# The early part with W added on VectorE, and the weights rounded, split and late-loaded in pieces of 768 columns instead of 512

### Which function is being tuned?

```python
# x (4, 256, 256); W (256, 256); A (8, 16, 256); Bm (8, 256, 16); 8 experts, the top 2 of each token
def cond(x, W, A, Bm, scalings, idx):              # idx: one adapter for each of the 4 batches
    H = einsum('btd,od->bto', x, W)
    xa = einsum('btd,brd->btr', x, A[idx])
    return H + einsum('btr,bor->bto', xa, Bm[idx]) * scalings[idx][:, None, None]

def ffn(hidden, gate_w, gate_b, w1, b1, w2, b2):
    x = hidden.reshape(-1, 256)
    top_vals, top_idx = top_k(x @ gate_w.T + gate_b, 2)
    routing = softmax(top_vals)
    out = 0
    for e in range(8):
        h = x @ w1[e].T + b1[e]
        x_glu, x_lin = h[:, 0::2], h[:, 1::2]
        y = x_glu * sigmoid(1.702 * x_glu) * (x_lin + 1.0)
        out += (y @ w2[e].T + b2[e]) * sum(routing * (top_idx == e))
    return out

result = x + ffn(cond(x, ...), ...)
```

### Which lines change?

W comes once more, transposed (w_T, 256 KB), by a load of its own ahead of the loads of x. TensorE makes only the adapter's part of an effective weight, two products a batch and one bank each, and no longer transposes W into it; VectorE adds w_T while it moves the result to w_eff (add_w), where ScalarE copied before. TensorE makes all four batches' weights first, projects tile 5 ahead of the ranks, and marks the up-projection's banks after the row numbers. The wait for the pair numbers stands behind the first nine gathers. The scratch tile prob_hot lies on w_T.

A piece of weights has 768 columns (two of them an expert) instead of 512 (three). That sets the size of every rounding, every low part and every late load. VectorE makes four pieces ahead of the loop where it made nine; in the loop it makes two in each step, but one in steps 3 and 4, where it made three in step 0 and two after it. ScalarE has two pieces left for the loop instead of three.

```diff
@@ -44,11 +44,12 @@
 C_W = C_ADAPT + BATCH
 C_A = C_W + KH * H
 C_BT = C_A + H
-PACK = C_BT + H
+C_WT = C_BT + H
+PACK = C_WT + KH * H
 
 W1C, W2C = KH * 2 * I, KH * H
 WC = W1C + W2C
-PIECE = 512
+PIECE = 768
 PIECES = WC // PIECE
 
 
@@ -171,16 +170,21 @@
         gate_b = pack_sb[:, C_GB:C_GB + E]
         own_scal = pack_sb[:, C_SCAL:C_SCAL + 1]
         adapter = pack_sb[:, C_ADAPT:C_ADAPT + BATCH].bitcast(I32)
+        gate_eff = w_eff[:].rearrange("p (b k) c -> p k b c", k=KH)[:, :, :, H:H + E]
         w_nat = pack_sb[:, C_W:C_W + KH * H].rearrange("p (k d) -> p k d", k=KH)
         a_all = pack_sb[:, C_A:C_A + H]
         b_T = pack_sb[:, C_BT:C_BT + H]
+        w_T = pack_sb[:, C_WT:C_WT + KH * H].rearrange("p (k d) -> p k d", k=KH)
+
+
+        prob_hot = pack_sb[:, C_WT:C_WT + NP * E].rearrange("p (n e) -> p n e", n=NP)
 
 
         ps_bg = bank[0][:, 0:E]
         ps_gate = [bank[1][:, 0:BATCH * E], bank[2][:, 0:BATCH * E]]
         GROUP = JT // 2
-        ps_logit = bank[4][:, 0:GROUP * E].rearrange("p (j e) -> p j e", e=E)
-        ps_w = [bank[n][:, 0:H] for n in (5, 6, 7, 3, 5, 6, 7, 3)]
+        ps_logit = bank[3][:, 0:GROUP * E].rearrange("p (j e) -> p j e", e=E)
+        ps_w = [bank[4 + b][:].rearrange("p (k d) -> p k d", k=KH) for b in range(BATCH)]
         ps_h = [bank[(1, 2, 0)[j % 3]][:, 0:H + E] for j in range(JT)]
         ps_rank = bank[3][:, 0:JT * E]
         ps_count = bank[3][:, 64:64 + E]
@@ -257,7 +261,8 @@
 
         @block.sync
         def _(sp):
-            sp.dma_start(pack_sb[:, C_W:PACK], pack[:, C_W:PACK]).then_inc(s_pack[1], 16)
+            sp.dma_start(pack_sb[:, C_W:C_WT], pack[:, C_W:C_WT]).then_inc(s_pack[1], 16)
+            sp.dma_start(pack_sb[:, C_WT:PACK], pack[:, C_WT:PACK]).then_inc(s_pack[2], 16)
             for b in range(BATCH):
                 sp.dma_start(xT_sb[:, b], xT[:, b]).then_inc(s_x[b], 16)
 
@@ -357,7 +362,6 @@
                                         rows[:, i], None).then_inc(s_scatter[i % SCATTERS], 16)
 
             AHEAD = 9
-            pool.wait_ge(s_pairidx, 1)
             pool.wait_ge(s_rowidx, 1)
             pool.wait_ge(s_hstored, 16 * BATCH)
             pool.wait_ge(s_first, 16)
@@ -365,6 +369,7 @@
                 gather(i)
             pool_high(6)
             pool_high(7)
+            pool.wait_ge(s_pairidx, 1)
             for i in range(TILES):
                 scatter(i)
                 if i + AHEAD < TILES:
@@ -389,10 +394,6 @@
                     act.copy(w_hi[:, piece(e, n)], w_raw[:, piece(e, n)]).then_inc(s_whi, 1)
                     done[0] += 1
 
-            def copy_w(n):
-                act.wait_ge(s_weffdone, n + 1)
-                act.copy(w_eff[:, n, 0:H], ps_w[n]).then_inc(s_weff, 1)
-
             def copy_h(j):
                 act.wait_ge(s_hdone, j + 1)
                 if j < GROUP:
@@ -406,24 +407,14 @@
             def copy_and_store_h(b):
                 for j in range(b * JB, (b + 1) * JB):
                     copy_h(j)
-                    if j < (b + 1) * JB - 1:
-                        split_high(1)
                 act.wait_ge(s_hcopied, j + 1)
                 act.dma_start(by_token(h_rows[b * SEQ:(b + 1) * SEQ]),
                               h_sb[:, b * JB:(b + 1) * JB].unsqueeze(1)).then_inc(s_hstored, 16)
                 if b < BATCH - 1:
-                    split_high(1)
-
-            for n in range(4):
-                copy_w(n)
-            copy_and_store_h(0)
-            copy_and_store_h(1)
-            for n in range(4, BATCH * KH):
-                copy_w(n)
-                if n % 2:
-                    split_high(1)
-            copy_and_store_h(2)
-            copy_and_store_h(3)
+                    split_high(2 if b == 1 else 1)
+
+            for b in range(BATCH):
+                copy_and_store_h(b)
             act.wait_ge(s_gap, 2)
             act.activation(prob[:, :, 0], gap[:, 0], ACT.Sigmoid).then_inc(s_prob, 1)
             act.activation(prob[:, :, 1], gap[:, 0], ACT.Sigmoid, scale=-1.0).then_inc(s_prob, 1)
@@ -479,7 +470,7 @@
                     seed(s + 1)
                 if live(s - 1):
                     copy_down(s - 1)
-                if s in (1, 2, 3):
+                if s in (1, 2):
                     split_high(1)
                 if s in TURN_PROB:
                     g = TURN_PROB[s]
@@ -554,6 +545,13 @@
                     2).to_broadcast([P, GROUP * TOPK, E]), ALU.is_equal))
                 dve.tensor_tensor(hot_sum[:, js], hot4[:, js, 0], hot4[:, js, 1], ALU.add).then_inc(s_hot, 1)
 
+            def add_w(b):
+                dve.wait_ge(s_weffdone, b + 1)
+                dve.tensor_tensor(w_eff[:, b * KH:(b + 1) * KH, 0:H], ps_w[b], w_T, ALU.add).then_inc(s_weff, 1)
+
+            dve.wait_ge(s_pack[2], 16)
+            for b in range(BATCH):
+                add_w(b)
             choose(0)
             choose(1)
 
@@ -656,7 +654,7 @@
                     dve.wait_ge(s_low[j // 4], 16)
                     add_pairs(0, j, s_lowsum)
 
-            split_low(3 * PIECES)
+            split_low(2 * PIECES)
             hT_low(0)
             for s in range(TILES + 1):
                 if live(s - 1):
@@ -668,7 +666,7 @@
                     add_low(range(3))
                 if live(s):
                     gate(s)
-                split_low(3 if s == 0 else 2)
+                split_low(1 if s in (3, 4) else 2)
                 if s == 7:
                     ring_waits()
                 if s == 8:
@@ -717,25 +715,20 @@
                 pe.matmul(ps_gate[d], a_all[:, d * P:(d + 1) * P], gate_scaled[:].rearrange("p b e -> p (b e)"),
                           start=False, stop=True).then_inc(s_gdone, 1)
 
-            def effective_w(n):
-                b, d = divmod(n, KH)
+            def effective_w(b):
                 pe.wait_ge(s_bscaled, b + 1)
-                if n >= 4:
-                    pe.wait_ge(s_weff, n - 3)
-                for k in range(KH):
-                    pe.matmul(ps_w[n][:, k * P:(k + 1) * P], w_nat[:, k, d * P:(d + 1) * P], ident[:],
-                              start=k == 0, stop=False, is_transpose=True)
-                pe.matmul(ps_w[n], a_all[:, d * P:(d + 1) * P], b_scaled[:, b], start=False, stop=True
-                          ).then_inc(s_weffdone, 1)
+                for d in range(KH):
+                    last = pe.matmul(ps_w[b][:, d], a_all[:, d * P:(d + 1) * P], b_scaled[:, b], start=True, stop=True)
+                last.then_inc(s_weffdone, 1)
 
             def logits_of(j):
                 pe.wait_ge(s_x[j // JB], 16)
-                product(ps_logit[:, j % GROUP], [(tokens(j, k), gate_eff[:, k, j // JB]) for k in range(KH)])
+                return product(ps_logit[:, j % GROUP], [(tokens(j, k), gate_eff[:, k, j // JB]) for k in range(KH)])
 
             def project(j, columns):
                 b = j // JB
                 pe.wait_ge(s_x[b], 16)
-                pe.wait_ge(s_weff, (b + 1) * KH)
+                pe.wait_ge(s_weff, b + 1)
                 if j >= 3:
                     pe.wait_ge(s_hcopied, j - 2)
                 product(ps_h[j][:, 0:columns], [(tokens(j, k), w_eff[:, b * KH + k, 0:columns]) for k in range(KH)]
@@ -743,7 +736,6 @@
 
             def ranks():
                 pe.wait_ge(s_hot, 2)
-                pe.wait_ge(s_weff, BATCH * KH)
                 marks = hot_sum[:].rearrange("p j e -> p (j e)")
                 pe.matmul(ps_rank, before[:], marks, start=True, stop=False)
                 for d in range(1, JT):
@@ -751,27 +743,18 @@
                 product(ps_count, [(ones[:], hot_sum[:, j]) for j in range(JT)]).then_inc(s_rank, 1)
 
             pe.wait_ge(s_const, CONSTS)
-            for n in range(4):
-                effective_w(n)
+            for b in range(BATCH):
+                effective_w(b)
             pe.wait_ge(s_geff, 2)
             for j in range(GROUP):
                 project(j, H + E)
-            for j in range(GROUP, JT - 1):
-                logits_of(j)
-            pe.wait_ge(s_x[BATCH - 1], 16)
-            product(ps_logit[:, GROUP - 1], [(tokens(JT - 1, k), gate_eff[:, k, BATCH - 1]) for k in range(KH)]
-                    ).then_inc(s_logit, 1)
-            for n in range(4, BATCH * KH):
-                effective_w(n)
+            for j in range(GROUP, JT):
+                last = logits_of(j)
+            last.then_inc(s_logit, 1)
             project(GROUP, H)
+            project(GROUP + 1, H)
             ranks()
-
-
-            for b in range(2):
-                for v in range(2):
-                    last = pe.matmul(ps_up[b][:, v], ones[:], ones[:, 0:1].to_broadcast([P, I]), start=True, stop=True)
-            last.then_inc(s_marked, 1)
-            for j in range(GROUP + 1, JT):
+            for j in range(GROUP + 2, JT):
                 project(j, H)
 
             pe.wait_ge(s_hcopied, 6)
@@ -780,6 +763,13 @@
                 pe.wait_ge(s_rowhot, n + 1)
```

(17 more changed lines are left out.)

### What did one profiled run look like?

One profiled execution on the slowest core, in us unless ns is written; L12 is line 12 of the kernel. 1 busy time (PEld: TensorE's weight loads), 2 busy tenths in 40 slices (PEclk: granted clock), 3 DMA queues, 4 the chain that ended last, 5 costly groups with the idle time before them and its releaser, 6 DMA issues.

```text
span 109.7 us, 2510 instructions
## 1 busy us (share of the span) xinstructions
PE 93.6 (85%) x681; PEld 81.1 (74%) x681; DVE 65.6 (60%) x206; ACT 64.9 (59%) x165; POOL 55.1 (50%) x71
## 2 busy tenths in 40 slices
PE   6999998979959889999799999999999999954000
PEld 2498896843427879898699999999999999933000
DVE  0250069998985968898848256546644444458920
ACT  3135589389713578866577766787777777712000
POOL 7600000000676842697877777777777773441400
PEclk9999999996799999999999999999999999998555
DMA  3999999992158886501366664324334432857890
GB/s 75 261 339 432 417 449 427 398 393 109 27 149 243 247 296 175 163 0 48 102 192 190 191 199 121 106 96 120 97 94 118 108 117 97 262 219 217 312 333 0
DMA packets 8252, 21.77 MB, mean 198 GB/s; under 512 B 1392, under 2 KB 1616, under 8 KB 8112
## 3 DMA queue, kind: packets, MB, share of 16 engines
q1 hardware_dynamic: 5152, 14.16, 36.7%
q0 software_dynamic: 2256, 6.16, 18.6%
q10 hardware_dynamic: 832, 1.29, 3.3%
HBM read 16.50 MB, written 5.11 MB: 197 GB/s over the span
## 4 chain that ended last, share of the span: by engine, by line
PE 51%; DMA 19%; DVE 10%; ACT 5%; issue 4%; SPq 2%; POOL 2%; ACTq 1%; DVEq 0%; POOLq 0%
PE up_banks L802 26%; PE bank L802 14%; DMA w_raw<-in_w 12%; DVE base L649 5%; PE bank L821 4%; DMA h_rows<-big 4%; PE bank L795 4%; DMA rows<-h_rows,row_idx 4%; ACT w_hi L389 3%; POOL rows L348 2%; SPq L262 2%; ACT big L400 1%; DVE top_idx L549 1%; DVE w_lo L509 1%; PE bank L694 1%
## 5 line engine op out<-in xcount | busy, mean ns | idle before, releaser
L348 POOL DMA_INDIRECT rows<-h_rows,row_idx x23 | 23.7, 1030 | 29.3 <-DMA h_rows<-big 22.6
L356 POOL DMA_INDIRECT pair_rows<-rows,pair_idx x23 | 22.6, 982 | 13.1 <-ACT rows L461 7.7
L802 PE MATMUL up_banks<-w_hi,hT_hi 128*128 x92 | 27.9, 304 | 0.8 <-DVE w_lo L509 0.7
L802 PE MATMUL up_banks<-w_hi,hT_lo 128*128 x92 | 25.9, 281 | 0.0
L802 PE MATMUL up_banks<-w_lo,hT_hi 128*128 x92 | 25.8, 281 | 0.0
L802 PEld LDWEIGHTS up_banks<-w_hi,hT_hi 128*128 128x128 f32 x92 | 17.4, 189 | 1.5 <-issue 1.3
L646 DVE TENSOR_TENSOR yT_lo<-bank,yT_hi 128x256 fp32r<-128x256 f32 x23 | 9.7, 421 | 13.6 <-ACT yT_hi L457 13.6
L802 PEld LDWEIGHTS up_banks<-w_lo,hT_hi 128*128 128x128 f32 x92 | 17.4, 190 | 0.0
L802 PEld LDWEIGHTS up_banks<-w_hi,hT_lo 128*128 128x128 f32 x92 | 17.3, 188 | 0.0
L509 DVE TENSOR_TENSOR w_lo<-w_raw,w_hi 128x512 fp32r<-128x512 f32 x24 | 15.9, 714 | 0.4 <-ACT w_hi L389 0.4
L461 ACT COPY rows<-bank 128x256 f32<-128x256 f32 x23 | 8.6, 372 | 12.7 <-PE bank L802 12.7
(11 more groups left out here) (127 smaller groups left out, 153.0 us busy)
## 6 DMA issues: line engine op xcount, KB each, us to landing
w_raw<-in_w SPq DMA_DIRECT2D x5, 768.0 KB, 11.3
w_raw<-in_w SPq DMA_DIRECT2D x9, 256.0 KB, 3.9
b_all<-in_b SPq DMA_DIRECT2D x1, 2048.0 KB, 18.0
big<-in_xT SPq DMA_DIRECT2D x4, 256.0 KB, 6.5
h_rows<-big ACTq DMA_DIRECT2D x4, 256.0 KB, 7.4
base<-in_x SPq DMA_DIRECT2D x4, 256.0 KB, 3.0
big<-pair_rows SPq DMA_DIRECT2D x2, 512.0 KB, 4.9
big<-pair_rows SPq DMA_DIRECT2D x4, 256.0 KB, 3.5
```

The lines of the kernel that those rows point to most:

```text
L348: pool.indirect_dma_start(rows[:, i], None, h_rows[:, :], bass.IndirectOffsetOnAxis(ap=row_idx[:, i:i + 1], axis=0)).then_inc(s_gather[i], 16)
L356: pool.indirect_dma_start(pairs[:, :], bass.IndirectOffsetOnAxis(ap=pair_idx[:, i:i + 1], axis=0), rows[:, i], None).then_inc(s_scatter[i ...
L802: last = pe.matmul(dst, lhsT[:, cut], which[:, bass.ds(weight + k * stride, I)], start=start and k == 0 and n == 0, stop=k == KH - 1 and n ...
```

### How fast was the old version?

| what | value |
|---|---|
| median of 3 runs | 111.59 us (111.58 to 114.14) |
| the profiled execution | 111.56 us, span 109.7 us |
| TensorE (PE) busy | 93.6 us, 85% of the span |
| VectorE (DVE) busy | 65.6 us, 60% |
| ScalarE (ACT) busy | 64.9 us, 59% |
| GpSimd (POOL) busy | 55.1 us, 50% |
| DMA | 21.77 MB, mean 198 GB/s |

### Faster or slower?

Run time went up by 2.6%.

| | kernel before | changed kernel |
|---|---|---|
| median of 10 runs each | 112.78 us (110.47 to 115.36) | 114.44 us (113.19 to 117.91) |
| ratio of the undisturbed runs | | 1.0256, 95% interval 1.0192 to 1.032 |
| profiled execution | 111.56 us, span 109.7 us | 117.51 us, span 115.8 us |

The kernel became 2.6% slower (1.5% by the medians of all ten), and 114.44 us lies above the forecast range of 110.0 to 113.2. Some executions of every kernel here take 1.5% or more longer than its shortest, whatever the edit; the ratios and the times set beside them leave these out, and both traces of the changed kernel are of such longer ones.

A forecast was written before the change was run, and what follows sets the result against it. Bounds: the chain up to the first gather, then the tile loop with TensorE nearly always busy. Sum: 111.6 - 1.0 (gather) - 0.3 (expert 5's load) + 1.3 + 0.6 (larger pieces) = 112.2 us; predicted 112.1 us, range 110.0 to 113.2.

The forecast's parts named there:

- the gain that should have paid for half of it: Ahead of the tile loop: the first gather was to gain about 1.0 us from an earlier last store of h.
- The loop loses 1.3 + 0.6 us: Tile loop: larger VectorE pieces make up-projection 6 wait 1.3 us longer and up-projection 7 about 0.6 us longer.
- The first gather starts 1.0 us earlier: Ahead of the loop: last store of h issued near 20.4, landing near 26.2 us, so the gather gains about 1.0 us.
- The row numbers come earlier and don't bind: Ahead of the first gather: row numbers, made at 25.50 us before, come a little earlier and do not hold it.
- The late load of expert 5 holds ScalarE less, 0.3 us: ScalarE's wait for expert 5's load: it hangs on the second gather instead of the third, worth 0.3 us.
- From up-projection 7 to the end all stays: End of the tile loop: the work after up-projection 7 is the same, with no gain or loss.

The follow-up runs named there:

- the first trace: Profiled execution of the changed kernel, set against the kernel before: 117.51 us, span 115.8 us.
- the second trace: The changed kernel run and profiled once more with no edit: 115.63 us, span 113.6 us; that run measured 1.0186 of the kernel before.
- the early part alone: The changed kernel with pieces of 512 columns, split as before, so only the early part is new: 1.0088 (1.0037 to 1.0139) of the kernel before.
- the pieces alone: The kernel before with only pieces of 768 columns and the new split plan: 112.23 and 112.80 us, against 111.76 us for the kernel before.

### Why was the prediction wrong?

The measured cause: in front of the up-projections of tiles 6 and 7 VectorE makes two low parts of 768 columns (1.83 us) after the gate of the tile before, and TensorE waits for both. With two more pieces made ahead of the loop, and so one piece in front of each, the changed kernel went from 1.0256 (1.0192 to 1.032) to 1.0025 (0.9964 to 1.0086) of the kernel before, some 2.6 us; 2.0 of them lie between up-projections 5 and 7 in its trace, and the rest in the tiles ahead of these, where two pieces beside GpSimd's roundings had held up-projection 4 too. The loss between 5 and 7 was forecast. What the forecast had wrong is the gain that should have paid for half of it: the new early part makes the first up-projection later, by 4.7 us in the first trace and by 1.7 in the second, where it should have made it earlier. With the pieces left at 512 columns, it costs 0.9% (1.0088, 1.0037 to 1.0139).

Step by step:

- *The loop loses 1.3 + 0.6 us.* Right. The forecast had up-projection 6 start 4.04 us after 5, from the 2.12 us between an up-projection and its pieces and two pieces at 0.96. Measured 4.08 and 4.06 us where it was 2.77 and 3.55, together 8.14 against 6.32, a loss of 1.82 us. A piece took 0.95 us (median) against 0.68 for 512 columns. The Trainium skill's page "VectorE: DVE Perf Modes", section "The perf-mode tier table (the rule you actually need)", puts an fp32 tensor_tensor at the 1x rate and so at a time in proportion to its columns. By that rule the trace agrees, less a fixed part (0.95 / 0.68 is 1.4 for 1.5 times the columns).
- *The first gather starts 1.0 us earlier.* This step failed. It started 1.9 us later in one trace and 1.6 later in the other (29.93 and 29.57 against 28.02), and with the six low parts made ahead of the loop still 0.4 later (28.46). The forecast put the last store of h near 20.4 us and its landing near 26.2. In the second trace, with TensorE's fast start, the store was issued at 21.46, not far off, and landed at 28.82, after 7.36 us where it had taken 4.22. The forecast let the 256 KB of the transposed W and the earlier issue lengthen it by 1.6 us together; it grew by 3.1. With the 256 KB left out (VectorE then adds W untransposed, with the same work and a wrong result), the early part alone went from 1.0088 to 0.9893 of before, and its last store landed at 27.07 instead of 29.2. The six traces with that load have the landing at 27.6 to 29.2, the four without it at 27.1 to 27.2. But the trace of the kernel without the load reaches up-projection 7 no sooner (56.08 against 55.99), so it is likely and not shown that its 2% come from the earlier landing.
- *The row numbers come earlier and don't bind.* They did not come earlier in the changed kernel, and in executions where TensorE's start-up products run slower they bind: in the first trace they were made at 29.47 instead of 25.50 and released the gather themselves, in the second at 25.59 and did not. The forecast never asked what stood behind them on TensorE: the marks, 0.86 us, were put behind the row numbers, and the 18 warm-up products, 5.87 us, behind the marks. They had ended at 30.8, just ahead of the first gathered tile at 31.0; in the first trace of the changed kernel they ended at 35.95, six microseconds after the gather had started, and held the first tile. In the second they ended at 31.35, and TensorE waited 1.46 us more for the gathered rows.
- *The late load of expert 5 holds ScalarE less, 0.3 us.* The wait is gone: ScalarE rounds its piece at 43.12 right behind its copy at 42.85, with no wait for a load. Its worth alone was not measured.
- *From up-projection 7 to the end all stays.* Off by a return of 1.1 us (54.5 against 55.6): before, VectorE waited 0.92 us for the first choices' rows ahead of the last gate, and where GpSimd's first scatter comes 8 us or more ahead of up-projection 7, instead of 5, it does not. This softened the loss, and it is why the pieces alone, with up-projection 7 late by 1.66 us, cost 0.7.

The sum for the second trace, from the table of starts: approach +1.7, from up-projection 0 to 5 +1.4 (16.49 against 15.05), from 5 to 7 +1.8, the rest -1.1, together the 3.9 us between spans of 113.6 and 109.7. In the first trace it is +4.7, +0.65, +1.8 and -1.1, together 6.1. The stretch up to up-projection 5, which the forecast put at nothing, loses most of this from up-projection 3 to 4: 3.85 and 3.99 us against 2.79. VectorE made two pieces there while GpSimd rounded weights; they took 2.92 and 3.07 us instead of 1.82, and the low part of y behind them came late. In a trace of the changed kernel with one warm-up block less, the same two pieces ended as the rounding began, took 1.82 us, and the distance was 3.00. The forecast priced a piece at 0.96 us everywhere. In the second trace the granted clock was also 0.50, the level of 1.2 GHz, from 36 to 38 us, after TensorE had waited 1.46 us for the first gathered rows; from up-projection 0 to 3 it took 9.49 us, where the first trace, at 1.00, took 8.83.

What stays open: how much of the loss of the whole change is the added load. It is 2% in the early part alone, but with the load taken out of the whole change the ratio was 1.021 (1.009 to 1.033), not to be told from the changed kernel's. In the traces of both kernels without the load the warm-up block behind slow start-up products held the first tile in place of the gather. The shares measured alone, 1.0 us and some 0.7 us, are less than the 2.9 us of the whole, because the return at the end is in the 0.7 and can't be had twice: up-projection 7 was 1.87 us late with the early part alone and 1.66 with the pieces alone, 3.5 together, and less one return of 1.1 that is 2.4 us of the 2.9. What neither part has by itself is the slow pair ahead of up-projection 4: from 3 to 4 it is 2.81 us with the early part alone and 2.99 with the pieces alone, against 3.85 and 3.99 with both. It can make up the last 0.5, but these are single traces, and 0.5 is also within what the intervals leave open.

### What carries over to other kernels?

When pieces are made larger, look at the last piece ahead of each consumer, not at the mean rate: if an engine must still make a piece after its own step's work, the consumer waits for all of it, so spend the slack ahead of the loop and leave one piece at most in front of a dependent product. Price a piece also beside the other engine's work: two of them took 2.9 to 3.1 us instead of 1.8 beside GpSimd's roundings and held a tile that the forecast had put at nothing. Bytes added to a stretch in which the queues are full can be paid by whatever store is waited for at the end of that stretch, and here to issue this store earlier did not bring it home earlier. And when an engine's last preparation moves later, follow what stands behind it in that engine's own order: filler that was free, such as warm-up products, can become part of the path.

### What did the runs show of the hardware?

- A store issued into full queues did not land earlier for being issued earlier. With the transposed W's 256 KB ahead of it, the last store of h (256 KB) took 7.7 us when issued at 21.13, 7.4 at 21.46, 6.3 at 22.91, 4.5 at 23.25, 3.0 at 25.25 and 2.3 at 25.34, and landed at 27.6 to 29.2; without them it took 4.2 to 4.6 us, issued at 22.60 to 23.03, and landed at 27.1 to 27.2. The DMA engines were busy for 0.9 or more of the time up to 25 us in all of these and for 0.13 or less from 27 to 28, so some of the landings came up to 2 us behind the traffic. The Trainium skill's page "DMA: Bandwidth & Descriptors", section "Queues, rings and completion order", says that the increment that reports a transfer is a strongly ordered write, which lands only after every earlier write of that DMA engine, across its queues. That would make such a store wait for weights of another queue; the long times of the early stores fit it, and no run here takes it apart.
- TensorE ran its first products slower in most traces of the changed early part. In the first trace of the changed kernel, with the granted clock shown as 1.00, four products of 8 columns took 1.02 us (0.58 before) and the sixteen adapter instructions 6.14 us (3.70 in the second trace). By the rows of its products or of its weight loads TensorE had paused 0.3 to 1.0 us for the first operands after its nine warm-up products; the second trace, with 0.3 us, stayed fast. Six of seven traces of the changed early part with nine of them had the sixteen instructions at 5.39 us or more (in four of these the granted clock from 8 to 12 us was 0.57 to 0.67); the one with a tenth had 3.70. The time did not follow (1.0064 against 1.0088), and one trace with ten is no proof that the pause is the cause.
- VectorE's subtractions slow down beside GpSimd's roundings: the two pieces at 45.26 us of the first trace, beside roundings from 44.28 to 48.87, took 2.92 us, and the two at 55.23, with GpSimd done rounding, 1.81. In the second trace a pair took 3.07 us beside a rounding. The Trainium skill's page "GPSIMD Engine Reference", section "1. Specifications", lists GpSimd's SBUF interfaces as shared with VectorE, with contention for instructions of two SBUF inputs, which these subtractions are. By that line the traces agree.
